# A linear-attention layer stack: the logits by 32x32 products of paired rows, the state products behind the second values

## The chip, the cores and the metric

The kernel runs on one core of one Trainium2 chip. The metric is the device time of one execution in microseconds (us). Three runs of the kernel before gave 2284.22, 2287.25 and 2287.3 us, median 2287.25. Five engines work beside each other, each through its own list of instructions in order: TensorE (PE, matrix products into PSUM), VectorE (DVE), ScalarE (ACT), GpSimd (POOL), and SyncE (SP), which here only issues DMA transfers. They wait for each other through counting semaphores.

## The reference

Two blocks work on the same input x (8 x 1024 rows of 128 numbers) after a layer normalisation without factors, and their results are added to x. One quantises its rows to 8 bits and multiplies them by an int8 matrix. The other, which has most of the work, is six layers on chunks of 256 rows:

```
q, k, v = x Wq + bq, x Wk + bk, x Wv + bv          16 heads of 8 numbers
u       = (q or k) * 8^-1/4 times omega (8 x 8)     per head
phi     = exp([u, -u] - |q or k|^2 * 0.5 * 8^-1/2) / 4   16 features per head
scores  = mask(phi(q) phi(k)^T) in chunks of 128
a       = (scores v + phi(q) state) / (scores 1 + phi(q) sum + eps)
h1      = layernorm(x + a Wo + bo);  x = layernorm(h1 + relu(h1 W1 + bf1) W2 + bf2)
```

"state" is the sum of phi(k) v^T over the chunks before. The *logits* are the arguments of exp: u, or -u, less the squares; a product of q with omega's signed columns, and a product of q's squares with a column pattern of -1.

## The kernel before, in words

The rows are cut into 16 units of 512 (4 chunks of 128). With six layers that makes 96 units of work, and a step of the main loop handles five of them at different stages: `pre` (first normalisation), `f` = step + 1 (projections, logits, features, values), `a` = step (scores, attention), `b` = step - 1 (output product, first layer norm, hidden layer) and `c` = step - 2 (second feed-forward product and norm). Every fifth step also has pieces of the quantised block. Each engine has the same loop over the steps, and inside it a fixed order written out by hand (TensorE: lines 465 to 509). All activations stay in SBUF; the DMAs are loads of x and the weights, and stores.

**TensorE's order in a step:** first scores of `a`, output product of `b`, projections of q and k of `f` (L304), second scores of `a` (L362), state products of `a` (`keys_values`, L377, into the PSUM bank B), first half of `feed_down` of `c` (L444), values of `f` (L336), both halves of the logits of `f` (L325), second half of `feed_down`, first `attend` of `a` (L395 for the state part, L404 for the scores part), transposes, two hidden products (L434), second `attend`, two more hidden products, transposes of z2 and of the attention (L428, L414).

**The logits before:** ScalarE copies q or k with its bias (`operands`, L521) and squares it (L523). A product on 32 rows holds four heads of 8; its 64 columns are their features. 32 products with 32x64 coefficients and 256 tokens run, half of them with omega on the copies (`term` 0), half with the pattern of -1 on the squares (`term` 1), which add up in PSUM. They stand in two halves, the second waiting for the first. The heads are ordered by `Q_HEADS` in the columns of Wq and Wk so that this layout comes out. Four exponentials (L534) write `feat`.

**The states:** `add_states` on VectorE reads bank B (eight additions of 128x36, L649, each waiting for the one before) and then spreads the sums into `st` (L654), which `attend` reads.

**PSUM banks:** three banks G0 to G2 go round as a ring (lines 189 to 204): a tenant waits until the third tenant before it has been read. `freed` names the signal for that.

**Width of products in `attend`:** `Step.wide` says how many of the eight groups of its state part are made by 64-token products (two) and not by 32-token ones (four); it is a number between 0 and 8 that follows the other products of the step, so that the sum of TensorE's instructions stays the same in every full step.

Of the kernel before, what the change touches and what calls it, by code (L numbers as in the profile page):

```python
# [12 lines left out]
P = 128  # L13
L = 6
# [26 lines left out]
C_SQ = C_OM + 64  # L41
C_EVEN = C_SQ + 64
# [17 lines left out]


Q_HEADS = (0, 8, 4, 12)


def build(nc, x, Wq, Wk, Wv, Wo, W1, W2, vectors, rows, bo_first, be2_last, wq_t, wscale, bias, const, out):
# [4 lines left out]
    with ExitStack() as ctx:  # L70
# [3 lines left out]
        def sem(name):  # L74
# [9 lines left out]
        om = sb("om", [P, L, 64])  # L84
# [10 lines left out]
        feat = sb("feat", [P, 2, 2, NG, T])  # L95
# [19 lines left out]
        hs = sb("hs", [P, T])  # L115
        xs = sb("xs", [P, T])
# [21 lines left out]
            projected operands_ready logits_half logits_ready features_ready q_masked v_projected v_stored  # L138
# [26 lines left out]
        class Step:  # L165


            def __init__(self, i):
                def unit(lag, end=U):
                    return i + lag if 0 <= i + lag < end else None  # L170

                self.i = i
                self.pre, self.f, self.a, self.b, self.c = unit(2, NB), unit(1), unit(0), unit(-1), unit(-2)
                self.more = self.c is not None and self.c < U - NB

                self.wide = 6 + (self.pre is not None) + 2 * (self.quant(4) is not None) - (i >= U - NB + 2)
                if i < 3:
                    self.wide = (0, 0, 6)[max(i, 0)]
                self.wide = min(self.wide, 8)
# [9 lines left out]
        freed = {"wo": ("t1_ready", 1, 1), "q": ("operands_ready", 4, 2), "k": ("operands_ready", 4, 4),  # L189
# [19 lines left out]
        def _(sp):  # L209
# [32 lines left out]
            for g in steps:  # L242
# [5 lines left out]
                if g.c is not None and g.c % NB == 0 and NB <= g.c < U - NB:  # L248
# [5 lines left out]
                    load_layer(l + 1)  # L254
                e = g.quant(0)
# [25 lines left out]
        def _(pe):  # L281
# [4 lines left out]
            def bank(what, u):  # L286
                before = tenant_before[what, u]
                if before is not None:
                    name, per, k = freed[before[0]]
                    ck.wait(name, before[1], per, k)  # L290
# [5 lines left out]
            def project(f, j):  # L296
# [7 lines left out]
                mm(bank("qk"[j], f)[:, :], weights(f, (W_Q, W_K)[j]), x_dim[:, f % NB, :], start=True, stop=True)\  # L304
                    .then_inc(s["projected"], 1)

            def logits(f, half):

                if half == 0:
                    ck.wait("operands_ready", f, 4, 4)  # L310
                    pe.wait_ge(s["om_ready"], L)
                    ck.wait("pw_ready", f - 1, 8, 8)
                else:
                    ck.wait("logits_half", f, 1, 1)
                for term in range(2):
                    for row in range(4):
                        rows4 = slice(32 * row, 32 * row + 32)
                        low = row < 2
                        X_bank = X[:, (row + 2 * half) % 4, :]
                        q_half = (0 if low else 1) ^ half  # L320

                        for j, part, at in ((0, 0 if low else 1, q_half), (1, 1 if low else 0, 1 - q_half)):
                            src = (qk, sq)[term]
                            coef = om[rows4, f // NB, :] if term == 0 else cst[rows4, C_SQ:C_SQ + 64]
                            last = mm(X_bank[64 * part:64 * part + 64, 256 * j:256 * j + 256], coef,  # L325
                                      src[rows4, j, 256 * at:256 * at + 256], start=term == 0, stop=term == 1,
                                      tile_position=(32 * row, 64 * part))
                        if term == 1 and half == 1:
                            last.then_inc(s["logits_ready"], 1)
                if half == 0:  # L330
                    last.then_inc(s["logits_half"], 1)
# [8 lines left out]
            def transpose_keys(f, g):  # L340
                ck.wait("features_ready", f, 4, 2 * g + 2)
                to = bank(("kt0", "kt1")[g], f)
                for n in range(CH):
                    last = pe.transpose(to[:, n * P:(n + 1) * P], feat[:, f % 2, 1, g, n * P:(n + 1) * P], ident)  # L344
                last.then_inc(s["k_transposed"], 1)

            def scores(a, m):
# [7 lines left out]
                for np_ in range(2):  # L355
                    n = 2 * m + np_
                    for g in range(NG):
                        for row in range(4):
                            for h in range(2):
# [3 lines left out]
                                          feat[rows4[row], a % 2, 1, g, tok], qm[rows4[row], g, :, tok], start=True, stop=True,  # L363
# [4 lines left out]
            def keys_values(a):  # L368
                ck.wait("ktok_stored", a, 2, 2)
                ck.wait("v_stored", a, 2, 2)  # L370
                ck.wait("att_ready", a - 1, 2, 2)
                for n in range(CH):
                    for g in range(NG):
                        for t in range(4):
                            head = 8 * g + 2 * t
                            at = (n * NG + g) * 4 * D1
                            last = mm(B[32 * t:32 * t + 32, at:at + 4 * D1], ktok[:, g, n * P + 32 * t:n * P + 32 * t + 32],  # L377
                                      vbd[:, a % 2, n, head:head + 2, :], start=True, stop=True, tile_position=(0, 32 * t))
                last.then_inc(s["kv_ready"], 1)

            def attend(a, m, wide):
                if m == 0:
                    ck.wait("state_ready", a, 1, 1)
                else:
                    ck.wait("att_ready", a, 2, 1)
                ck.wait("pw_ready", a, 8, 4 * m + 4)
                for cp in range(2):
                    for g in range(NG):

                        size = HC if 2 * cp + g < wide else 32  # L390
                        for t in range(P // size):
                            tok = t * size % HC
                            n = 2 * m + t * size // HC
                            at = (cp * H + 8 * g) * D1
                            mm(B[size * t:size * (t + 1), at:at + 8 * D1],  # L395
# [528 lines left out]
```

## Time and profile before

| what | us |
|---|---|
| runs, median of 3 | 2287.25 |
| the profiled execution | 2288.69 |
| its span on the core | 2286.9 |
| TensorE busy | 2209.5 (97%) |
| VectorE busy | 1719.9 (75%) |
| ScalarE busy | 1220.3 (53%) |
| GpSimd busy | 931.6 (41%) |
| logits, TensorE (L325), copies and squares | 134.6 + 123.9 |
| state products (L377) | 74.0 |

The span is from the first to the last instruction of the profiled execution. Busy times are those in which the engine works on at least one instruction; an engine that is busy most of the time and stands in most of the chain of work that ended last sets the time. The mean granted clock of TensorE is 0.997 of full speed. A float32 product is two matmul instructions in the trace, and a transpose is one. SyncE's queue (SPq) shows how long each issue of a transfer holds it.

### The profile page before, as it was taken

To read this page: it belongs to the slowest core of one execution; us is meant where nothing else is said; L and a number is where in the kernel's file an instruction comes from. 1 tells how busy PE (TensorE), PEld (TensorE's weight loads), DVE (VectorE), ACT (ScalarE), POOL (GpSimd) and SP (SyncE) were. 2 spreads that over 40 slices of the span, in tenths; PEclk is the share of its full clock that TensorE was granted. 3 is DMA by queue.
4 is the path that set the end of the run, shared out by engine and by line. 5 is a ranking of instruction groups with operands and counts; after the bars stand their busy time and mean duration, and the time that the engine had idled before them with its cause. 6 is when DMAs were issued, how large, how long until landed. Compare 5 with 4: busy or idle time off the path is not lost.

```text
span 2286.9 us, 134726 instructions
## 1 busy us (share of the span) xinstructions
PE 2209.5 (97%) x60740; PEld 1650.6 (72%) x60740; DVE 1719.9 (75%) x5548; ACT 1220.3 (53%) x2033; POOL 931.6 (41%) x1025
## 2 busy tenths in 40 slices
PE   4999999999999999999999999999999999999996
PEld 3677777777777777777777777777777777777775
DVE  3777878777777777777777777777777777777775
ACT  3455555555555555555555555555554555554542
POOL 3465655343434342424343434343434343333324
PEclk9999999999999999999999999999999999999999
DMA  3000000010000010000001000001000000101011
GB/s 77 18 13 21 18 18 13 4 35 4 13 4 13 4 35 4 13 4 13 4 9 30 13 4 13 4 9 30 13 4 13 4 13 4 31 22 32 22 32 30
DMA packets 52810, 37.59 MB, mean 16 GB/s; under 512 B 2960, under 2 KB 50704, under 8 KB 52240
## 3 DMA queue, kind: packets, MB, share of 16 engines
q1 hardware_dynamic: 52240, 28.99, 4.6%
q8 instruction: 480, 7.86, 1.5%
q14 instruction: 90, 0.74, 0.1%
HBM read 20.59 MB, written 8.39 MB: 13 GB/s over the span
## 4 chain that ended last, share of the span: by engine, by line
PE 91%; POOL 3%; issue 2%; DVE 2%; ACT 1%; DMA 0%; SPq 0%; POOLq 0%; ACTq 0%
PE G L444 16%; PE G L434 16%; PE B L404 9%; PE X L362 9%; PE X L325 9%; PE G L304 7%; PE B L395 6%; PE G L421 4%; PE G L428 4%; PE G L336 4%; PE G L344 3%; PE B L377 3%; PE G L414 2%; DVE pw L633 1%; POOL rstd L791 1%
## 5 line engine op out<-in xcount | busy, mean ns | idle before, releaser
L633 DVE TENSOR_TENSOR pw<-X,cst 128x512 f32<-128x512 f32 x768 | 474.0, 681 | 159.3 <-PE X L362 159.2
L534 ACT ACTIVATE feat<-X 128x512 f32<-128x512 f32 x384 | 198.3, 602 | 538.5 <-PE X L325 538.5
L444 PE MATMUL G<-w,relu 128*128 128x128 f32 x3072 | 393.0, 281 | 0.8 <-ACT relu L550 0.8
L434 PE MATMUL G<-h_dim,w 128*128 128x512 f32 x768 | 377.9, 614 | 9.9 <-ACT h_dim L570 1.7
L444 PEld LDWEIGHTS G<-w,relu 128*128 128x128 f32 x3072 | 357.1, 191 | 41.6 <-issue 35.8
L550 ACT ACTIVATE relu<-G,vec 128x512 f32<-128x512 f32 x384 | 264.1, 688 | 162.4 <-PE G L434 152.1
L789 POOL TENSOR_TENSOR vep<-mv,cst 128x4 f32<-128x4 f32 x224 | 46.0, 205 | 712.0 <-DVE mv L621 712.0
L625 DVE TENSOR_SCALAR z<-t,mv,rstd 128x128 f32<-128x128 f32 x768 | 213.9, 344 | 158.4 <-POOL rstd L791 158.4
L816 POOL TENSOR_TENSOR hs<-z,r 128x512 f32<-128x512 f32 x96 | 122.3, 1274 | 475.2 <-DVE z L625 475.2
L540 ACT ACTIVATE qm<-feat,cst 128x512 f32<-128x512 f32 x384 | 256.6, 725 | 0.0
L362 PEld LDWEIGHTS X<-qm,feat 32*64 32x64 f32 x12288 | 186.2, 131 | 96.4 <-DVE pw L633 75.4
L521 ACT ACTIVATE qk<-G,vec 128x512 f32<-128x512 f32 x192 | 132.2, 688 | 217.3 <-PE G L304 217.3
L404 PE MATMUL B<-vbd,pw 128*32 128x18 f32 x24576 | 245.0, 186 | 2.9 <-issue 2.9
L362 PE MATMUL X<-qm,feat 32*64 32x128 f32 x12288 | 232.8, 279 | 7.0 <-DVE pw L633 3.9
L404 PEld LDWEIGHTS B<-vbd,pw 128*32 128x32 f32 x24576 | 230.2, 109 | 12.0 <-issue 3.5
L791 POOL TENSOR_TENSOR rstd<-vep,cst 128x4 f32<-128x4 f32 x224 | 228.6, 1020 | 17.5
L434 PEld LDWEIGHTS G<-h_dim,w 128*128 128x128 f32 x768 | 130.1, 189 | 125.1 <-issue 69.9
L304 PE MATMUL G<-x_dim,w 128*128 128x512 f32 x384 | 184.4, 603 | 2.1 <-ACT x_dim L592 2.1
L395 PEld LDWEIGHTS B<-st,feat 128*64 128x64 f32 (+1 forms) x3780 | 112.3, 126 | 94.1 <-issue 74.7
L835 POOL TENSOR_TENSOR xs<-z,r 128x512 f32<-128x512 f32 x96 | 121.9, 1269 | 118.2 <-DVE z L625 118.2
L617 DVE BATCH_NORM_STATS2 stats<-t 128x6 f32<-128x128 f32 x768 | 166.6, 281 | 3.4
L649 DVE TENSOR_TENSOR cum<-cum,B 128x36 f32<-128x36 f32 x720 | 137.6, 191 | 21.3
(69 smaller groups left out, 3315.2 us busy)
## 6 DMA issues: line engine op xcount, KB each, us to landing
xin<-in_x SPq DMA_DIRECT2D x16, 256.0 KB, 4.1
xe<-in_x SPq DMA_DIRECT2D x16, 256.0 KB, 3.2
result<-res SPq DMA_DIRECT2D x16, 256.0 KB, 2.4
xin<-result SPq DMA_DIRECT2D x16, 256.0 KB, 4.1
result<-x_tok SPq DMA_DIRECT2D x16, 256.0 KB, 3.9
w<-in_W SPq DMA_DIRECT2D x12, 256.0 KB, 4.7
r<-in_rows SPq DMA_DIRECT2D x6, 448.0 KB, 3.6
w<-in_Wq SPq DMA_DIRECT2D x6, 64.0 KB, 2.2
```

The costliest lines, as they stand in the source:

```text
L304: mm(bank("qk"[j], f)[:, :], weights(f, (W_Q, W_K)[j]), x_dim[:, f % NB, :], start=True, stop=True)\
L325: last = mm(X_bank[64 * part:64 * part + 64, 256 * j:256 * j + 256], coef, src[rows4, j, 256 * at:256 * at + 256], start=term == 0, stop=t ...
L362: last = mm(X[HC * h:HC * (h + 1), row, at:at + P].rearrange("p (v t) -> p v t", v=2), feat[rows4[row], a % 2, 1, g, tok], qm[rows4[row], ...
L395: mm(B[size * t:size * (t + 1), at:at + 8 * D1], feat[:, a % 2, 0, g, n * P + HC * cp + tok:n * P + HC * cp + tok + size], st[:, 2 * n + c ...
L404: last = mm(B[32 * t:32 * t + 32, 0:2 * H * D1].rearrange("p (c h k) -> p c h k", c=2, h=H)[:, :, head, :], pw[:, m, row, at:at + 32], vbd ...
L434: mm(bank(("h0", "h1", "h2", "h3")[k], b)[:, :], weights(b, W_1 + k * P), h1_dim[:, :], start=True, stop=True)\
L444: last = mm(to[:, n * P:(n + 1) * P], relu[:, k, n * P:(n + 1) * P], weights(c, W_2 + k * P), start=(k == 0), stop=(k == FB - 1))
L540: act.activation(qm[:, g, e, :], feat[:, f % 2, 0, g, :], ACT.Copy, scale=cst[:, C_EVEN + e:C_EVEN + e + 1])\
L550: act.activation(relu[:, k, :], bank_of[("h0", "h1", "h2", "h3")[k], b][:, :], ACT.Relu, bias=vec[:, b // NB, V_BF1 + k:V_BF1 + k + 1]).th ...
L625: last = v.tensor_scalar(dst[:, n * P:(n + 1) * P], src[:, n * P:(n + 1) * P], mv[:, i, n, 0:1], rstd[:, i, n:n + 1], ALU.subtract, ALU.mult)
L633: v.tensor_tensor(pw[:, m, row, :].rearrange("p (a t) -> p a t", a=8), X[:, row, :].rearrange("p (a t) -> p a t", a=8), cst[:, C_CAUSAL:C_ ...
L791: g_.tensor_tensor(rstd[:, i, :], vep[:, i, :], pow4, ALU.pow).then_inc(s[signal], 1)
```

## The change

The logits become 16 products of 32x32 coefficients and 512 tokens. Each has a block of 32 rows in a new tensor `pairs`: 16 rows of q or k (two heads) and under them the 16 rows of their squares, so one product with omega above and -1 below gives what two added before. Since the copies and the squares are written by ScalarE on their own partitions, 32 transfers (16 rows of 512 numbers each, 32 KB) issued by SyncE set them there in every step, each batch of eight as soon as its operand is written. `logits` waits for the eight transfers of each row (`paired0` to `paired3`), rows 2 and 3 (k) first. Each exponential waits for its row alone. `feat` becomes `qf` and `kf`, and the order of heads in Wq and Wk is the natural one. The logits move behind the second half of `feed_down`.

The state products are made a step earlier, for `f` instead of `a`, behind the second `attend` (TensorE), into a bank of the ring (`kv`, between h1 and h2). The additions move to the end of VectorE's step; the spreading stays where it was (`spread_states`). `attend` uses 32-token products only, and in their place `Step.halved` splits up to four (six at the end) of the products with 512 tokens into two of 256. GpSimd's pairs of multiplication and addition work in place without the buffers `hs` and `xs`.

```diff
+                self.halved = 4 - 2 * (self.pre is not None) - 4 * (self.quant(4) is not None) + 2 * (i >= U - NB + 2)
+                self.halved = max(self.halved, 0)
...
-                            ("kt0", g.f), ("kt1", g.f), ("h0", g.b), ("h1", g.b), ("h2", g.b), ("h3", g.b),
+                            ("kt0", g.f), ("kt1", g.f), ("h0", g.b), ("h1", g.b), ("kv", g.f), ("h2", g.b), ("h3", g.b),
...
@@ SyncE, in each step ahead of the loads and stores of the quantised block
+                if g.f is not None:
+                    ck.wait("logits_ready", g.f - 1, 4, 4)
+                    for j in range(2):
+                        for term in range(2):
+                            src = (qk, sq)[term]
+                            ck.wait("operands_ready", g.f, 4, 2 * j + term + 1)
+                            for i in range(NG):
+                                row = 32 * (2 * j + i) + 16 * term
+                                for c in range(4):
+                                    at = HC * i + 16 * c
+                                    sp.dma_start(pairs[row:row + 16, c, :], src[at:at + 16, j, :])\
+                                        .then_inc(s[f"paired{2 * j + i}"], 16)
...
+            def wide(to, coef, src, halved):
+                if halved:
+                    mm(to[:, 0:T // 2], coef, src[:, 0:T // 2], start=True, stop=True)
+                    return mm(to[:, T // 2:T], coef, src[:, T // 2:T], start=True, stop=True)
+                return mm(to[:, :], coef, src, start=True, stop=True)
...
+            def logits(f):
+                if f == 0:
+                    pe.wait_ge(s["om_ready"], L + 1)
+                ck.wait("pw_ready", f - 1, 8, 8)
+                for row in (2, 3, 0, 1):
+                    rows4 = slice(32 * row, 32 * row + 32)
+                    ck.wait(f"paired{row}", f, 128, 128)
+                    for c in range(4):
+                        last = mm(X[32 * c:32 * c + 32, row, :], om[rows4, f // NB, :], pairs[rows4, c, :], start=True, stop=True,
+                                  tile_position=(32 * row, 32 * c))
+                    last.then_inc(s["logits_ready"], 1)
...
@@ TensorE's order in a step
                 if g.a is not None:
                     scores(g.a, 1)
-                    keys_values(g.a)
                 if g.c is not None:
                     feed_down(g.c, 0)
                 if g.f is not None:
                     values_in(g.f)
-                    logits(g.f, 0)
-                    logits(g.f, 1)
                 if g.c is not None:
                     feed_down(g.c, 1)
+                if g.f is not None:
+                    logits(g.f)
...
                 if g.a is not None:
-                    attend(g.a, 1, max(g.wide - 4, 0))
+                    attend(g.a, 1)
+                if g.f is not None:
+                    keys_values(g.f)
                 if g.b is not None:
-                    hidden(g.b, 2)
-                    hidden(g.b, 3)
+                    hidden(g.b, 2, g.halved > 2)
+                    hidden(g.b, 3, g.halved > 3)
...
@@ ScalarE
-                ck.wait("logits_ready", f, 4, 4)
+                row = (2, 3, 0, 1)[i]
+                dst = qf[:, f % 2, row, :] if row < 2 else kf[:, row - 2, :]
+                ck.wait("logits_ready", f, 4, i + 1)
...
@@ VectorE: one addition at the start, and the order in a step
+            v.tensor_tensor(om[:, :, :], om[:, :, :], cst[:, C_SQ:C_SQ + 32].unsqueeze(1).to_broadcast([P, L, 32]), ALU.add)\
+                .then_inc(s["om_ready"], 1)
...
                 if g.a is not None:
                     mask_scores(g.a, 1)
-                    add_states(g.a)
+                    spread_states(g.a)
...
                 if g.a is not None:
                     divide(g.a, 1)
+                if g.f is not None:
+                    add_states(g.f)
```

## Rows read from the trace of the kernel before

**Rows 1.** The page's span, busy time of each engine, and chain that ended last.

```profile
span 2286.9 us, 134726 instructions
PE 2209.5 (97%) x60740; PEld 1650.6 (72%) x60740; DVE 1719.9 (75%) x5548; ACT 1220.3 (53%) x2033; POOL 931.6 (41%) x1025
...
PE 91%; POOL 3%; issue 2%; DVE 2%; ACT 1%; DMA 0%; SPq 0%; POOLq 0%; ACTq 0%
```

**Rows 2.** Timeline of one step: start us, us, engine line operation count, idle before.

```profile
1020.56 1.88 PE L304 MATMUL G<-x_dim,w 128*128 128x512 f32 x4
...
1021.62 0.69 ACT L521 ACTIVATE qk<-G,vec 128x512 f32<-128x512 f32 x1 [2.49 <-PE G L304]
...
1022.37 1.21 PE L362 MATMUL X<-qm,feat 32*64 32x128 f32 x64
...
1023.51 0.77 PE L377 MATMUL B<-vbd,ktok 128*32 128x36 f32 x64
...
1024.21 2.05 PE L444 MATMUL G<-w,relu 128*128 128x128 f32 x16
...
1027.09 0.69 PE L325 MATMUL X<-qk,om 32*64 32x256 f32 x16
...
1028.33 0.69 PE L325 MATMUL X<-qk,om 32*64 32x256 f32 x16
...
1029.38 2.05 PE L444 MATMUL G<-w,relu 128*128 128x128 f32 x16
...
1031.37 0.72 PE L395 MATMUL B<-st,feat 128*64 128x72 f32 x16
...
1033.92 0.78 ACT L570 ACTIVATE h_dim<-G,vec 128x512 f32<-128x512 f32 x1 [1.00 <-PE G L428]
...
1034.84 1.96 PE L434 MATMUL G<-h_dim,w 128*128 128x512 f32 x4
...
1044.58 0.69 ACT L521 ACTIVATE qk<-G,vec 128x512 f32<-128x512 f32 x1 [2.11 <-PE G L304]
```

**Rows 3.** Timeline of SyncE's queue: start us, us that an issue occupies it.

```profile
461.19 0.38 SPq L263 DMA_DIRECT2D result<-res  x1
...
462.86 0.43 SPq L230 DMA_DIRECT2D w<-in_Wv  x1
463.34 0.43 SPq L231 DMA_DIRECT2D r<-in_rows  x1
...
833.07 1.94 SPq L230 DMA_DIRECT2D w<-in_Wv  x1
```

**Rows 4.** DMA issues on the page: KB each, median us from issue to landing.

```profile
w<-in_Wq SPq DMA_DIRECT2D x6, 64.0 KB, 2.2
...
wi<-in_weight_q SPq DMA_DIRECT2D x1, 16.0 KB, 2.3
```

**Rows 5.** Windows of early steps: busy time of each engine, granted clock, DMA share.

```profile
35.50:36.00 0.50, 0.00 (x0) 0.00 (x0) 0.00 (x0) 0.50 (x2) 0.00 (x0) 0.50 0.00 0
...
41.50:42.00 0.50, 0.50 (x9) 0.22 (x16) 0.00 (x0) 0.11 (x1) 0.00 (x0) 0.50 0.00 0
42.00:42.50 0.50, 0.50 (x41) 0.50 (x41) 0.00 (x0) 0.50 (x2) 0.00 (x0) 0.97 0.00 0
```

**Rows 6.** Timeline of TensorE in the same early stretch.

```profile
36.13 2.01 PE L362 MATMUL X<-qm,feat 32*64 32x128 f32 x64 [2.41 <-ACT qm L540]
38.07 3.78 PE L304 MATMUL G<-x_dim,w 128*128 128x512 f32 x4
```

**Rows 7.** Groups by line and form: count, busy us, mean ns, idle before.

```profile
L434 PE MATMUL G<-h_dim,w 128*128 128x512 f32 x768 | 377.9, 614 | 9.9 <-ACT h_dim L570 1.7
...
L649 DVE TENSOR_TENSOR cum<-cum,B 128x36 f32<-128x36 f32 x720 | 137.6, 191 | 21.3
...
L395 PE MATMUL B<-st,feat 128*64 128x72 f32 x2364 | 115.4, 234 | 1.4 <-DVE st L654 1.4
...
L395 PE MATMUL B<-st,feat 128*32 128x72 f32 x1416 | 39.2, 232 | 1.3 <-DVE st L654 1.0 <-DVE a_tok L667 0.2
```

More of the change, by code:

```diff
@@ L287, in bank @@
                 before = tenant_before[what, u]
-                if before is not None:
+                if before is not None and before[0] == "kv":
+                    ck.wait_state(before[1], state_adds(before[1]))
+                elif before is not None:
                     name, per, k = freed[before[0]]
@@ L303, in project @@
                         ck.wait("xdim_stored", f - NB, 1, 1)
[L304 to L331, printed above, removed]
+                wide(bank("qk"[j], f), weights(f, (W_Q, W_K)[j]), x_dim[:, f % NB, :], halved).then_inc(s["projected"], 1)
+            def logits(f):
[9 more added lines that the diff above has]
+                    last.then_inc(s["logits_ready"], 1)
             def values_in(f):
@@ L366, in scores, with keys_values @@
                                 last.then_inc(s["scores_ready"], 1)
[L368 to L371, printed above, removed]
+            def keys_values(f):
+                ck.wait("ktok_stored", f, 2, 2)
+                ck.wait("v_stored", f, 2, 2)
+                to = bank("kv", f)
                 for n in range(CH):
@@ L388, in attend @@
                     for g in range(NG):
[L390 to L393, printed above, removed]
+                        for t in range(4):
+                            n, i = 2 * m + t // 2, t % 2
+                            tok = n * P + HC * cp + 32 * i
                             at = (cp * H + 8 * g) * D1
-                            mm(B[size * t:size * (t + 1), at:at + 8 * D1],
-                               feat[:, a % 2, 0, g, n * P + HC * cp + tok:n * P + HC * cp + tok + size],
+                            mm(B[32 * t:32 * t + 32, at:at + 8 * D1], qf[:, a % 2, g, tok:tok + 32],
                                st[:, 2 * n + cp, g, :], start=(cp == 0 and g == 0), stop=False,
-                               tile_position=(0, size * t), skip_group_check=True)
+                               tile_position=(0, 32 * t), skip_group_check=True)
                 for head in range(H):
@@ L429, in transpose_z, with hidden @@
                 last.then_inc(s[done], 1)
-            def hidden(b, k):
+            def hidden(b, k, halved):
                 if k == 0:
                     ck.wait("h1_dim_ready", b, 1, 1)
-                mm(bank(("h0", "h1", "h2", "h3")[k], b)[:, :], weights(b, W_1 + k * P), h1_dim[:, :], start=True, stop=True)\
-                    .then_inc(s["hidden_ready"], 1)
+                wide(bank(("h0", "h1", "h2", "h3")[k], b), weights(b, W_1 + k * P), h1_dim[:, :], halved).then_inc(s["hidden_ready"], 1)
             def feed_down(c, half):
@@ L877, in constants @@
     c[:, C_STATE:C_STATE + 8 * D1] = (p[:, None] // FE == head[None, :]) / FE
-    feature = np.arange(64)
-    same = p[:, None] // D % 4 == feature[None, :] // FE
+    row, feature = p % 32, np.arange(32)
+    same = row[:, None] % 16 // D == feature[None, :] // FE
     sign = np.where(feature % FE < M, 1.0, -1.0)
-    c[:, C_OM:C_OM + 64] = same * sign[None, :] * HEAD_SCALE
-    c[:, C_SQ:C_SQ + 64] = -1.0 * same
+    c[:, C_OM:C_OM + 32] = same * (row[:, None] < 16) * sign[None, :] * HEAD_SCALE
+    c[:, C_SQ:C_SQ + 32] = -1.0 * same * (row[:, None] >= 16)
     c[:, C_EVEN] = p // FE % 2 == 0
```

100 lines of the change are left out of this document (46 added, 54 removed).

## The prediction

> **What bounds the kernel now.** I read the page first: TensorE is busy for 97% of the span and makes 91% of the chain that ended last, while DMA and SyncE's queue have 0% of that chain [rows 1]. So a change is worth what it takes from, or puts into, TensorE's own order. Next comes the timeline of one step, where the reader sees that order with hardly an idle moment. The mark I count from is t0, the end of the first copy of q (L521) on ScalarE. In the step shown, t0 is 1021.62 + 0.69 = 1022.31; in the next it is 1044.58 + 0.69 = 1045.27; a step is thus 22.96 us [rows 2]. Last I read SyncE's queue, because the change gives it work that it never had: it issues a transfer now and then, and each issue holds it for about 0.43 us [rows 3].
>
> **The logits.** Today they run from 1027.09 to 1029.38, 2.30 us, with a wait of the second half for the first in between [rows 2]. A 512-column pass takes about (1.96 - 0.61) / 3 = 0.45 us (four in 1.96, the last one 0.614 long) [rows 2, 7], and every float32 product is two passes (L434 has 384 products and 768 instructions). The 64 passes of 256 columns are therefore 64 x 0.225 = 14.4 us of streaming, and the second half does its share, 7.2, between 1028.33 and 1029.38: 1.05 us, so 6.9 of 8 possible tiles at a time. The change has 32 passes of 512 columns, the same 14.4 us, on 16 tiles. The least is two passes in a row, 0.9; if no more tiles than today run at once, 2.1. I take 1.05 to 1.1, the same efficiency on twice the tiles. Alone this would save about 1.2 us a step.
>
> **The transfers, on the path.** The squares and rows must first be set beside each other by 32 transfers of 16 rows (32 KB) in every step, all from SyncE's queue, one behind the other. In a run of issues without waits the next one starts 463.34 - 462.86 = 0.48 us after the last [rows 3]. None of the rows is an SBUF-to-SBUF transfer. The nearest are an issue that reads SBUF, 0.38 us, and one that took 1.94 [rows 3]; the 64 KB of L230 and the 448 KB of L231 hold the queue for the same 0.43, so I don't expect it to shrink with 32 KB. I take 0.475 a piece (0.42 to 0.6 is the range). For landing I take the 2.2 us from issue of a 64 KB load (16 KB took 2.3) [rows 4]; no row has SBUF on both sides, and I let it be 1.8 to 2.6.
>
> ScalarE makes the four operands 0.7 us apart, faster than eight issues (3.8 us), so only the first operand counts and the queue then runs through: issue number n starts at t0 + 0.05 + (n - 1) x 0.475. The order of issue is q, square of q, k, square of k, and the products start with rows 2 and 3, those of k, whose halves come last. Row 2 needs issues 25 to 28: its last starts at t0 + 12.9 and lands at t0 + 15.1. Row 3 needs number 32: t0 + 14.8 + 2.2 = t0 + 17.0. Rows 0 and 1 are there by then.
>
> When does TensorE arrive? Between t0 and the logits stand the second scores (to 1023.51), then feed_down 0 and the values (1024.21 to 1027.09, 2.88) and now also feed_down 1 (1029.38 to 1031.37, 1.99), with the state products (0.70) gone from here: 1023.51 + 2.88 + 1.99 = 1028.38, which is t0 + 6.1 [rows 2]. TensorE waits in order, so everything behind the logits waits too: attend, the transposes, the hidden products, and with them the next step's projection, from which the next t0 comes. The wait is from t0 + 6.1 to t0 + 15.1, then again a moment for row 3.
>
> The Trainium skill speaks against this (DMA: Bandwidth & Descriptors, section Issuing engines are not separate DMA queues): it calls the sequencer's time to start a transfer usually small beside the transfer. By that the 32 issues would not count. Here the row of 0.43 us decides against it. What the kernel would do if the rule held is the first rival below.
>
> **The clock.** After a wait of some 2.4 us behind little work TensorE's granted clock stood at 0.50 in an early step (1.2 GHz), and it came back to 2.4 GHz near 42.0, 5.9 us after TensorE had started again at 36.13 [rows 5, 6]. In that stretch the first scores took 2.01 us for 1.21 and the projection 3.78 for 1.88 [rows 2, 6]. A wait of 9 us in every step is longer, so I count on half the clock from row 2's start until t0 + 15.1 + 5.9 = t0 + 21.0. Row 2 still ends before row 3's data. The other three rows, 0.9 us, become 1.7 or 1.8: TensorE is through with the logits at E = t0 + 18.8. The remaining 2.2 us do about 1.25 us of work (ratios 1.66 and 2.0): another 0.95 lost.
>
> **From E to the next t0.** Before, it took from 1029.38 to 1045.27, 15.89 us [rows 2]. Off go 1.99 for feed_down 1. On come:
> - the state products, 1024.21 - 1023.51 = 0.70;
> - attend in 32-token products only: 64 passes of 39.2 / 1416 = 27.7 ns are 1.77 us a step, against (115.4 + 39.2) / 96 = 1.61 today [rows 7], so 0.16;
> - the hidden products in halves: eight more passes, whose weight load hides (128-column passes follow each other at 1.99 / 16 = 0.124 us, 512-column ones at 0.45, so a split costs some 0.014), 0.1; with no weight load hidden it would be up to 1.5;
> - new waits. ScalarE had 1.00 us in hand before the first h_dim [rows 2], and now starts its exponentials without feed_down 1 as cover: 0 to 1.0. The z2 transposes take the bank of the state products, so they wait for eight additions of 0.19 us, which follow the second division, against 1.96 us of hidden products [rows 2, 7]: 0 to 0.6. I take 0.5 for both.
>
> That makes 15.36, and 16.3 with the clock. VectorE's state additions move to the end of its step and the 0.19 us pieces are no more than before; GpSimd's two products write straight into their targets and are as long as before. Both are covered by the 9 us in which TensorE waits; without that cover the z2 wait above is their price. One addition of the coefficients at the start costs nothing that the first loads don't hide.
>
> **The sum.** A step becomes 18.8 + 16.3 = 35.1 us, 12.1 more. There are 96 steps with logits: 1166 us. The first two or three have less work in front of the logits, and I add 10. Against the profiled execution's span of 2286.9 this gives 3463, and 3465 with the 1.8 us around it; the profiled execution is 1.4 us above the median of the timed runs, which is nothing here.
>
> **The rivals.**
> 1. *Faster.* An issue between two SBUF places is short. It decides at (6.1 - 2.2) / 31 = 0.12 us an issue: below that row 3 is there when TensorE comes. Then the step gains 1.25 on the logits and gives back 0.26 for attend and halves and about 0.25 in waits: 0.74 x 96 = 71, so 2216 us (2190 to 2260). For it: the transfers are small, and SyncE's queue has nothing else to do in most steps. Against: the least in [rows 3] is 0.38, three times the limit. It gets 5%. The rule of the Trainium skill named above would lead here.
> 2. *The clock stays up.* Row 2's products and the transfers may leave too short a pause, or the return is quicker. Without the 0.8 and the 0.95 a step is 33.35: 3297 us. Against: the early step, where a shorter pause was enough [rows 5, 6]. 15%.
> 3. *The queue is slower.* If issues with 16 partitions on both sides take 0.58, 31 x 0.105 = 3.3 more, and if one issue a step meets a hold-up like the 1.94 one [rows 3], 1.5 more: 3465 + 4.8 x 96 = 3925. 12%.
> 4. The tiles don't run 16 at a time. That adds at most about 1.2 us a step, to 3580, and stays within my forecast.
>
> My forecast has 68%. With 0.42 an issue and 1.8 for landing it is 3270, with half of the third rival's additions 3695. The range of 3250 to 3740 takes in the second rival and leaves out the first and most of the third. Faster by over 0.2% (about what a measurement of this kernel can tell from no change) only in the first rival, 0.05; within 0.2% would need an issue time just above its limit, 0.01; slower 0.94.
>
> **What would show it.** SyncE's timeline in a step should have 32 issues about 0.475 apart over some 15 us. TensorE should stand idle for 8 to 10 us ahead of the first product of row 2, released by a DMA into the paired rows, and again briefly ahead of row 3. The granted clock should be 0.5 in the 2 us before the first attend, its mean clearly under 0.997. TensorE's busy share should fall to 70 to 75%. The chain should show SyncE's queue and DMA with a third of the span. The forecast is wrong if issues follow at 0.1 us, or if the chain has no SyncE in it; it is wrong in size if the idle time is right and the stretch from E to the next t0 isn't 16.

## The result, and the profile after

The changed kernel takes 4158.0 us (4141.47 to 4161.95, 4 runs) against 2287.28 (2284.22 to 2287.31, 4 runs) for the kernel before: a ratio of 1.8171 [1.8118, 1.8224]. The forecast had the sign and the mechanism, a queue of issues on which TensorE waits. The size was wrong: 693 us more than the 3465 forecast, and outside its range.

The page of the kernel after, its first part and the chain, where [rows 1] had TensorE at 97% of the span and 91% of the chain:

```profile
span 4139.7 us, 137601 instructions
PE 2491.9 (60%) x60680; PEld 1816.4 (44%) x60680; DVE 1680.6 (41%) x5549; ACT 1233.5 (30%) x2033; POOL 924.7 (22%) x1025
...
SPq 44%; PE 38%; issue 9%; DMA 5%; DVE 2%; ACT 2%; POOL 0%; POOLq 0%; ACTq 0%
...
pairs<-sq SPq DMA_DIRECT2D x1536, 32.0 KB, 2.0
```

SyncE's queue now makes 44% of the chain, and "issue", time for which the profile shows no wait, has grown from 2% to 9%. The last line says that a transfer lands 2.0 us after its issue.

The mark t0 (end of the first copy of q) is 2019.73 + 0.69 = 2020.42 in the step shown here. First ScalarE's row of that copy, then the timeline of SyncE's queue in the step (start, duration, line, how many):

```profile
2019.73 0.69 ACT L521 ACTIVATE qk<-G,vec 128x512 f32<-128x512 f32 x1 [2.26 <-PE G L310]
```
```profile
2020.49 5.40 SPq L260 DMA_DIRECT2D pairs<-qk  x8
2025.94 5.01 SPq L260 DMA_DIRECT2D pairs<-sq  x8
2030.99 5.01 SPq L260 DMA_DIRECT2D pairs<-qk  x8
2036.05 5.01 SPq L260 DMA_DIRECT2D pairs<-sq  x8
```

Eight issues take 5.06 us from start to start, 0.63 each; the forecast had taken 0.475 from [rows 3]. TensorE's timeline of the same stretch, with the end of the step before it, answers to [rows 2]:

```profile
2002.45 1.19 PE L396 MATMUL B<-st,qf 128*32 128x72 f32 x32
...
2009.01 1.25 PE L404 MATMUL B<-vbd,pw 128*32 128x18 f32 x126
2012.41 0.24 PE L404 MATMUL B<-vbd,pw 128*32 128x18 f32 x2 [2.15 <-issue]
...
2015.54 0.63 PE L428 MATMUL G<-cst,z 128*128 128x128 f32 x4 [0.32 <-DVE cum L651]
...
2024.40 1.95 PE L443 MATMUL G<-w,relu 128*128 128x128 f32 x16
2040.05 1.93 PE L331 MATMUL X<-pairs,om 32*32 32x512 f32 x8 [13.70 <-DMA pairs<-sq]
2042.49 1.99 PE L331 MATMUL X<-pairs,om 32*32 32x512 f32 x24 [0.51 <-DMA pairs<-sq]
```

The reader is to see two things. TensorE is through with feed_down 1 at t0 + 5.9 (forecast 6.1) and then stands idle for 13.70 us until row 2 has landed. And in the second attend it stops 126 products in, for 2.15 us, with nothing to wait for. The waits of TensorE over the whole span (us, times, longest):

```profile
PE X L331 <- DMA pairs<-sq: 1418.1, 192, 17.2
PE B L404 <- issue: 104.8, 60, 2.3
PE G L379 <- issue: 64.7, 35, 2.3
```

The first is 14.8 us in each of 96 steps. The other two are the stops with nothing to wait for, 169.5 us together, in the products of attend with the values (L404) and in the state products (L379). The granted clock by stretches, with TensorE's busy time and instructions first in each line:

```profile
2036.00:2040.00 4.00, 0.00 (x0) 0.00 (x0) 0.00 (x0) 0.00 (x0) 0.00 (x0) 0.50 0.25 55
2040.00:2044.40 4.40, 3.84 (x32) 0.49 (x32) 0.00 (x0) 0.60 (x1) 0.00 (x0) 0.50 0.11 25
2044.40:2048.00 3.60, 3.60 (x165) 3.26 (x158) 0.00 (x0) 3.28 (x6) 0.00 (x0) 0.50 0.00 0
2048.00:2050.00 2.00, 2.00 (x38) 1.74 (x29) 1.53 (x7) 0.81 (x2) 0.00 (x0) 0.81 0.03 8
```

After the idle stretch the logits and the first 4 us behind them run at 0.50, which is 1.2 GHz.

### The profile page after: what moved, and what is told of

Same layout as the page of the kernel before. It is cut to its first block, busy times and chain, and to the rows that moved or that the text cites. A ratio compares the mean times of both kernels' runs of the same rounds, so it can differ in the third digit from the quotient of the medians.

```text
span 4139.7 us, 137601 instructions
## 1 busy us (share of the span) xinstructions
PE 2491.9 (60%) x60680; PEld 1816.4 (44%) x60680; DVE 1680.6 (41%) x5549; ACT 1233.5 (30%) x2033; POOL 924.7 (22%) x1025
## 3 DMA queue, kind: packets, MB, share of 16 engines
q8 instruction: 480, 7.86, 0.8%
## 4 chain that ended last, share of the span: by engine, by line
SPq 44%; PE 38%; issue 9%; DMA 5%; DVE 2%; ACT 2%; POOL 0%; POOLq 0%; ACTq 0%
SPq L260 44%; PE B L404 6%; DMA pairs<-sq 5%; PE X L331 5%; PE B L396 4%; PE G L310 4%; PE G L308 3%; PE G L428 3%; PE G L309 3%; PE X L364 3%; PE G L421 2%; PE G L346 2%; ACT qk L521 2%; DVE cum L651 1%; PE G L379 1%
## 5 line engine op out<-in xcount | busy, mean ns | idle before, releaser
L331 PE MATMUL X<-pairs,om 32*32 32x512 f32 x3072 | 376.4, 1055 | 1418.1 <-DMA pairs<-sq 1418.1
L532 ACT ACTIVATE kf<-X 128x512 f32<-128x512 f32 x192 | 114.8, 598 | 2130.5 <-PE X L331 2130.5
L404 PE MATMUL B<-vbd,pw 128*32 128x18 f32 x24576 | 301.0, 198 | 104.8 <-issue 104.8
L404 PEld LDWEIGHTS B<-vbd,pw 128*32 128x32 f32 x24576 | 292.0, 127 | 108.7 <-issue 108.7
L538 ACT ACTIVATE qm<-qf,cst 128x512 f32<-128x512 f32 x384 | 255.9, 722 | 0.0
L364 PE MATMUL X<-qm,kf 32*64 32x128 f32 x12288 | 232.3, 278 | 3.4 <-DVE pw L634 2.4
L364 PEld LDWEIGHTS X<-qm,kf 32*64 32x64 f32 x12288 | 185.8, 131 | 86.6 <-DVE pw L634 69.1
L396 PEld LDWEIGHTS B<-st,qf 128*32 128x32 f32 x6144 | 139.0, 138 | 175.9 <-issue 175.0
L308 PE MATMUL G<-h_dim,w 128*128 128x256 f32 x596 | 198.0, 415 | 6.5 <-ACT h_dim L568 1.7
L823 POOL TENSOR_TENSOR h<-z,r 128x512 f32<-128x512 f32 x96 | 121.3, 1264 | 319.7 <-DVE z L626 319.7
L309 PE MATMUL G<-h_dim,w 128*128 128x256 f32 x596 | 182.5, 389 | 0.0
L396 PE MATMUL B<-st,qf 128*32 128x72 f32 x6144 | 181.1, 277 | 0.5 <-DVE st L658 0.5
## 6 DMA issues: line engine op xcount, KB each, us to landing
xin<-in_x SPq DMA_DIRECT2D x16, 256.0 KB, 3.9
xe<-in_x SPq DMA_DIRECT2D x16, 256.0 KB, 2.9
result<-res SPq DMA_DIRECT2D x16, 256.0 KB, 2.5
xin<-result SPq DMA_DIRECT2D x16, 256.0 KB, 2.9
result<-x_tok SPq DMA_DIRECT2D x16, 256.0 KB, 2.7
w<-in_W SPq DMA_DIRECT2D x12, 256.0 KB, 4.9
```

The lines of the kernel that those rows point to most:

```text
L308: mm(to[:, 0:T // 2], coef, src[:, 0:T // 2], start=True, stop=True)
L309: return mm(to[:, T // 2:T], coef, src[:, T // 2:T], start=True, stop=True)
L331: last = mm(X[32 * c:32 * c + 32, row, :], om[rows4, f // NB, :], pairs[rows4, c, :], start=True, stop=True, tile_position=(32 * row, 32 * c))
L364: last = mm(X[HC * h:HC * (h + 1), row, at:at + P].rearrange("p (v t) -> p v t", v=2), kf[rows4[row], g, tok], qm[rows4[row], g, :, tok], ...
L396: mm(B[32 * t:32 * t + 32, at:at + 8 * D1], qf[:, a % 2, g, tok:tok + 32], st[:, 2 * n + cp, g, :], start=(cp == 0 and g == 0), stop=False ...
L404: last = mm(B[32 * t:32 * t + 32, 0:2 * H * D1].rearrange("p (c h k) -> p c h k", c=2, h=H)[:, :, head, :], pw[:, m, row, at:at + 32], vbd ...
```

## The experiments

**1. What an issue costs.** The kernel before, with eight batches of eight transfers put ahead of its loads on SyncE's queue:

```diff
+            for k in range(8):
+                sp.dma_start(relu[16 * k:16 * k + 16, 0, :], xin[16 * (7 - k):16 * (7 - k) + 16, 0, :]).then_inc(s["mic"], 16)
...
+                sp.dma_start(relu[16 * k:16 * k + 16, 1, :], W1[0, 16 * k:16 * k + 16, :]).then_inc(s["mic"], 16)
...
```

> The kernel before, with eight batches of eight transfers put ahead of everything else on SyncE's queue, each batch awaited before the next: 16 rows of 2 KB SBUF to SBUF, DRAM to SBUF, SBUF to DRAM; 128 rows of 256 bytes SBUF to SBUF (32 KB each so far); 64 rows of 2 KB (128 KB); 16 rows of 256 bytes (4 KB); 32 rows of 2 KB to every second partition (64 KB); 32 rows of 2 KB (64 KB). Only the issue times in SyncE's timeline count. Theory (an issue between two SBUF places costs more on the queue, whatever it moves): 0.63 us apart for all SBUF-to-SBUF forms, about 0.475 with DRAM on one side. Rival 1 (few long rows are what costs): 0.63 for the 16-row forms on any side, 0.475 for 128 rows. Rival 2 (bytes back up the queue): 128 KB clearly slower than 32 KB, 4 KB clearly faster.

SyncE's queue, in the order of the batches (16 rows SBUF to SBUF; DRAM to SBUF; SBUF to DRAM; 128 rows of 256 B; 64 rows, 128 KB; 16 rows of 256 B, 4 KB; 32 rows into every second partition; 32 rows):

```profile
3.55 5.02 SPq L213 DMA_DIRECT2D relu<-xin  x8
9.98 3.60 SPq L216 DMA_DIRECT2D relu<-in_W  x8
15.06 3.57 SPq L219 DMA_DIRECT2D result<-xin  x8
19.89 5.04 SPq L222 DMA_DIRECT2D relu<-xin  x8
26.20 4.97 SPq L225 DMA_DIRECT2D relu<-xin  x8
32.95 4.97 SPq L228 DMA_DIRECT2D relu<-xin  x8
39.09 4.95 SPq L231 DMA_DIRECT2D relu<-xin  x8
45.58 4.96 SPq L234 DMA_DIRECT2D relu<-xin  x8
```

An issue with SBUF on both sides takes 0.62 to 0.63 us whether it moves 4 KB or 128 KB; one with DRAM on either side 0.45. All rows of issues that the forecast had were of the second kind.

**2. Half the issues, the same bytes.** The rows of the pairs are interleaved, q or k on even partitions and squares on odd ones, so that one transfer serves 32 rows:

```diff
-                            for i in range(NG):
-                                row = 32 * (2 * j + i) + 16 * term
-                                for c in range(4):
-                                    at = HC * i + 16 * c
-                                    sp.dma_start(pairs[row:row + 16, c, :], src[at:at + 16, j, :])\
-                                        .then_inc(s[f"paired{2 * j + i}"], 16)
+                            for c in range(4):
+                                sp.dma_start(pairs[HC * j + term:HC * j + HC:2, c, :], src[32 * c:32 * c + 32, j, :])\
+                                    .then_inc(s[f"paired{j}"], 16)
```

> The same rows and bytes by 16 transfers of 64 KB a step and not 32 of 32 KB: the heads' order in Wq and Wk and the coefficients' rows are changed so that q and its squares go to every second partition, 32 rows at a time. Theory (number of issues): the last lands near 0.05 + 15 x 0.63 + 2.0 = 11.6 us after the first operand instead of 22.1; about 1 us of this is lost because all four products' rows now start together on the slow clock: 4158 - 9.5 x 96 = 3250 us. Rival (bytes or landing limit): within 2% of 4158.

It takes 3173.7 us (3250 expected), 984 less, and the wait is 641.2 us for 1418.1: the number of issues counts, not the bytes.

**3. Two queues.** The 16 transfers of k are issued from ScalarE's queue:

```diff
-                    for j in range(2):
+                    for j in range(1):
...
+                                act.dma_start(pairs[row:row + 16, c, :], (qk, sq)[term][at:at + 16, 1, :])\
+                                    .then_inc(s[f"paired{2 + i}"], 16)
```

> The changed kernel with the 16 transfers of k and its squares issued from ScalarE's queue, behind its four operands, and the 16 of q left with SyncE. Theory (the 0.63 us are the issuing queue's own time): both run side by side, the last of k lands near 2.1 + 15 x 0.63 + 2.0 = 13.6 us after the first operand instead of 22.1, 8.4 less: 4158 - 8.4 x 96 = 3350 us. Rival (one generator serves both queues): issues on both take about 1.25 us, and the time stays within 2% of 4158.

It takes 3324.5 us. Both queues of one step, side by side:

```profile
1614.45 6.08 SPq L260 DMA_DIRECT2D pairs<-qk  x8
1620.57 5.04 SPq L260 DMA_DIRECT2D pairs<-sq  x8
```
```profile
1615.56 6.55 ACTq L562 DMA_DIRECT2D pairs<-qk  x8
1622.15 5.08 ACTq L562 DMA_DIRECT2D pairs<-sq  x8
```

They issue at the same time and each at its own pace, so the 0.63 us belongs to the queue that issues. The page "DMA: Bandwidth & Descriptors" of the Trainium skill, section "Issuing engines are not separate DMA queues", says that a second engine saves only the sequencer's time to start a transfer. The runs agree that it saves this time. That the time is usually small beside the transfer, as the section also says, does not fit these transfers: an issue takes 0.63 us beside 2.0 for landing, and 32 in a row take 20 us.

**4. The rest of the change, without its transfers.** They run for the first unit only, and the logits of all later units read that unit's rows:

```diff
-                if g.f is not None:
+                if g.f == 0:
...
-                    ck.wait(f"paired{row}", f, 128, 128)
+                    ck.wait("operands_ready", f, 4, 4)
+                    ck.wait(f"paired{row}", 0, 128, 128)
```

> The changed kernel with the 32 transfers made for the first unit alone; later units take the logits of the first one's rows (their own are left out) and wait only for their operands. Theory (the transfers' issue time is the whole loss, and the gap in front of the last products of the second attend is a wait for instructions that the new order brings and that the transfers have nothing to do with): 2287 less 71 from my sum for cheap transfers plus 1.9 x 96 = 180 for the gap, about 2395 us, with the clock at 0.99 or more. Rival (the gap comes with the idle time or the slow clock): no gap here, about 2216 us.

It takes 2498.3 us, 103 more than expected, at a mean granted clock of 0.969. So the transfers, with the clock that they cost, make about 4158 - 2498 = 1660 of the 1871 us, and the other 211 come from the rest of the change. The first rival of the prediction had this rest at 71 us faster. The waits of TensorE in this version (us, times, longest) and three lines of one step show what is there:

```profile
PE B L404 <- issue: 110.2, 95, 2.3
PE G L379 <- issue: 87.3, 44, 2.5
```
```profile
1224.80 1.33 PE L331 MATMUL X<-pairs,om 32*32 32x512 f32 x32
...
1229.56 0.38 PE L404 MATMUL B<-vbd,pw 128*32 128x18 f32 x24 [1.33 <-issue]
...
1238.37 0.32 PE L379 MATMUL G<-vbd,ktok 128*32 128x36 f32 x11 [2.24 <-issue]
```

The new logits themselves are about 1 us shorter than the old 2.30, but 197 us of stops without a wait stand in the runs of short products (L404, L379), some 2 us a step. The split into 1660 and 211 is rough: the edit gives TensorE three instructions more in each step (1283 in its trace for 1280), and by experiment 6 this moves the stops. All of them are 215 us here and 170 in the changed kernel. Without its stops this version would take about 2284 us, an estimate, as long as the kernel before; why it would not be 71 faster stays open.

**5. Is it the place of the state products?** The first idea was that the state products stand too close behind the second attend. One hidden product is put between them:

```diff
-("kt0", g.f), ("kt1", g.f), ("h0", g.b), ("h1", g.b), ("kv", g.f), ("h2", g.b), ("h3", g.b),
+("kt0", g.f), ("kt1", g.f), ("h0", g.b), ("h1", g.b), ("h2", g.b), ("kv", g.f), ("h3", g.b),
```

> The changed kernel with one edit: the state products stand behind the third hidden product and not between the second attend and it (and their bank one place later in the ring). Theory (TensorE runs through the 160 products of attend and the 32 behind them faster than its next block of instructions arrives, so it stands 2 us in the middle): the long hidden product gives the block time, the gap goes, 4158 - 1.9 x 96 = 3980 us. Rival (the gap is a wait for a bank or a signal of the state products): it moves along with them, and the time stays within 20 us of 4158.

It takes 4148.3 us, which is no change (the runs of the changed kernel lie between 4141 and 4162). The stop in attend stays (L404 100.3 us), only that at L379 falls, to 13.2. The idea fell; of its rival the time came true, but the stop in attend did not move along with the state products.

**6. Is it where TensorE's instructions are loaded?** The page counts 480 loads on the instruction queue ("q8 instruction: 480, 7.86"), 16 KB each. The trace of the kernel before has 123,052 instructions of TensorE, and from the start of one load to the start of the next come 256.0 of them on average, so a load holds 256; call these a block. Both kernels keep a step at about 1280, five blocks, and so each block ends at almost the same place of every step. If a stop stands where a block ends among short products, a shift of all ends must move the stops, and make some in the kernel before too. 33 products of four columns (132 instructions) stand at the start of both kernels and do nothing else; they take 14 us there and put TensorE's next product 6 us back (24.83 for 18.98 in the kernel before):

```diff
+            for k in range(33):
+                mm(B[:, 0:4], cst[:, C_ID:C_ID + P], cst[:, C_ID:C_ID + 4], start=True, stop=True)
```

> The kernel before, with 33 four-column products (132 TensorE instructions) once at its start and nothing else. Each step has 1280 TensorE instructions, which is five blocks of 256 as the instruction queue loads them (480 loads of 16 KB in 96 steps), so this moves the ends of the blocks by half a block in every step. Theory (TensorE stands at the end of a block that it ran through faster than the next one loads; the block that now ends inside the second attend holds nothing but its 10 ns instructions): a gap of about 2.4 us in the second attend of every step, 2287 + 2.4 x 96 = 2515 us (2430 to 2560). Rival (the gap in the changed kernel belongs to its order, its banks or its waits, not to where blocks end): within 0.5% of 2287.

> The changed kernel with the same 33 small products at the start. Theory of blocks: their ends go from 17, 273, 527, 784 and 1041 instructions behind the step's start to 143, 399, 654, 908 and 1165; the end in the state products (1041, all dense instructions before it) is gone, and the gap of 2.2 us in the second attend with it; what is left is 0.2 to 1.0 behind the first attend: 4158 - 1.3 x 96 = 4030 us. Rival (the gap belongs to the order): it stays in the second attend and the time within 20 us of 4158.

The kernel before goes to 2562.6 us, 12% longer by 33 tiny products. That is just above the range expected, and most of its 212 us of stops are not in attend, where they were expected. Its longest waits, its timeline at one stop, and the instruction queue (packets, MB, share) in the window from 1014.3 to 1014.7:

```profile
PE B L379 <- issue: 101.8, 65, 3.1
PE B L406 <- issue: 56.5, 106, 2.5
```
```profile
1014.59 0.74 PE L379 MATMUL B<-vbd,ktok 128*32 128x36 f32 x61
1017.17 0.26 PE L379 MATMUL B<-vbd,ktok 128*32 128x36 f32 x3 [1.85 <-issue]
```
```profile
q8 instruction: 1, 0.02, 20.2%
```

The kernel before has the same state products (L377) without a stop, as its group shows (busy time, mean ns, idle time before):

```profile
L377 PE MATMUL B<-vbd,ktok 128*32 128x36 f32 x6144 | 74.0, 201 | 0.0
```

The load's packet is there between 1014.3 and 1014.7, and TensorE goes on at 1017.17, 2.5 to 2.9 us later. The packed traces of all 14 kernels here show the same. Number the instructions that a trace has of TensorE from 0, in order of start, and take the number modulo 256: each of the 1218 stops without a wait (over 0.15 us; 10 of them in the kernel before) stands at 193, 194 or 195. The 742 stops of over 1 us end 2.15 to 3.22 us after the start of the last load. In none of the traces do two loads start less than 3.2 us apart. In the changed kernel 98 blocks take under 3.3 us without their stop, and 96 of them end in a stop; of the 381 that take over 3.6 us none does. In the shifted kernel before this is less clean (117 of 143, and 120 of 334), so the time of one block does not decide alone.

With the shift the changed kernel takes 4256.1 us, and not the 4030 expected: its stops went to the state products (147.5 us there and 55.1 in attend, for 64.7 and 104.8). All its stops grew from 170.5 to 231.2, which accounts for 61 of the 98 us that it lost; the rest is not explained. That ends of blocks set the stops is shown by the shift and by the places of the stops; which shift is a good one was not foretold.

**7. Transfers a step ahead.** With experiment 2's 16 transfers, the projections and the transfers are made one step earlier, and logits and state products stand where they stood before; five small products at the start set the ends of blocks:

```diff
-                self.pre, self.f, self.a, self.b, self.c = unit(2, NB), unit(1), unit(0), unit(-1), unit(-2)
+                self.pre, self.p, self.f, self.a, self.b, self.c = unit(3, NB), unit(2), unit(1), unit(0), unit(-1), unit(-2)
...
+                if g.p is not None:
+                    project(g.p, 0, g.halved > 4)
+                    project(g.p, 1, g.halved > 5)
```

> A version for gain: projections, operands and transfers one step earlier (16 transfers of 64 KB as in half_issues, from SyncE), so that a whole step lies between the transfers and the logits; the logits and the state products stand where they stood in the kernel before; five small products at the start set the ends of the instruction blocks. Theory (the transfers are only a matter of lead: 16 x 0.63 = 10 us fit into a step of 22): no wait for transfers, logits 1.3 us instead of 2.3, attend and halves 0.26 more, one more short step at the start: 2287 - 0.75 x 96 + 5 = 2220 us, clock 0.99. Rival (32x32 products or the transfers cost something even when no wait is left): at or above 2287.

> The version with the transfers a step ahead, with 56 small products at its start and not 5 (204 instructions more): the block ends of all steps go from inside each second attend's last part to its first, and to the first attend's second half. No other edit. Theory (what keeps this version above the kernel before is where its instruction blocks end, 1.6 us a step in gaps ahead of and inside dense products): the gaps go to about 0.3, 2405 - 1.3 x 96 = 2280 us or below, down to 2230 if the first attend's products also run at 10 ns again. Rival (the transfers beside them slow TensorE): the first attend stays at 1.6 us and the time above 2350.

> The same with 51 small products: block ends 20 instructions later than with 56. Theory of blocks: within 1% of that one, as no end crosses from a slow to a dense part. Rival: none of its own; a difference of more than 2% says that single places of ends matter more than the theory has it.

The first takes 2405.0 us, ratio 1.0528 [1.0496, 1.056]. TensorE waits for a transfer into the pairs in one place alone (6.4 us, at the start), and the logits take half of the old 2.30, as its timeline shows; the two longest of its other waits are stops:

```profile
1020.53 1.14 PE L328 MATMUL X<-pairs,om 32*32 32x512 f32 x32
```
```profile
PE B L401 <- issue: 99.0, 92, 3.7
PE G L440 <- issue: 46.2, 57, 2.1
```

So the transfers are hidden, and 145 of the 185 us above the 2220 expected are stops. With 56 small products it takes 2372.7 us (1.0376 [1.036, 1.0391]), not the 2280 expected: the stops fell from 152 to 66 us, but the longer start took 16 us, and both signs of the rival came, a time above 2350 and a first attend that stays at 1.64 us (experiment 8 comes back to it). With 51 it takes 2323.2 (1.0165 [1.0146, 1.0184]): twenty instructions more or less are worth 2%, where 1% was expected. With 51 TensorE's stops at L401 are down to 5.1 us, and another wait leads: pw, 58.5 us in 20 places. VectorE's timeline and SyncE's at one of these:

```profile
253.71 0.87 DVE L614 BATCH_NORM_STATS2 stats<-xe 128x6 f32<-128x128 f32 x4 [2.77 <-DMA xe<-in_x]
...
254.92 2.45 DVE L630 TENSOR_TENSOR pw<-X,cst 128x512 f32<-128x512 f32 x4
```
```profile
247.14 3.41 SPq L257 DMA_DIRECT2D pairs<-sq  x4
250.65 0.52 SPq L263 DMA_DIRECT2D xe<-in_x  x1
```

The load of xe stood behind the 16 issues on SyncE's queue, and VectorE, which works in order, held pw behind it.

**8. The load first.** It is moved ahead of the transfers; a second version has 44 small products for 51:

```diff
+                e = g.quant(0)
+                if e is not None:
+                    ck.wait("ze_ready", e - 1, 1, 1)
+                    ck.wait("x_shifted", e - 1, 1, 1)
+                    sp.dma_start(blocks(xe[:, :]), x_v[e, :, :, :]).then_inc(s["xe_loaded"], 16)
                 if g.p is not None:
...
-            for k in range(51):
+            for k in range(44):
```

> This is ahead_51 with one thing moved: SyncE issues the load of xe ahead of the step's 16 transfers, and not behind them. In ahead_51 TensorE waited 58.5 us in 20 places for pw (VectorE), and there VectorE itself had waited for xe from DMA (2.77 us in the step shown). Theory: the load stood behind 16 issues on SyncE's queue, so the wait goes with the move, to under 8 us in all, and the time falls by 50 to 2270 (2255 to 2285), just under the kernel before. Rival: VectorE's own order makes pw late in those steps (statistics of xe stand ahead of pw whether the load is there or not, 1.2 us each): then about 25 of the 58.5 stay and the time is near 2295.

> loads_first with 44 small products at the start for 51, so 28 instructions fewer, and the ends of TensorE's 256-instruction blocks stand where they stand in the kernel before, 28 instructions later in each step. Theory of block ends: the first attend took 1.43 to 1.67 us in ahead_51 against 1.27 before, because its end of a block stands differently; with before's places it comes back to about 1.3, 0.2 us a step, and the time is about 20 below loads_first, near 2250. Rival: attend in 32-token products alone, with 36 instructions more of the state in 32 pieces, is what makes it longer, and 28 instructions of shift change nothing: within 8 us of loads_first.

The first takes 2249.7 us, ratio 0.9852 [0.9836, 0.9869], a little below the range expected, and the wait for pw falls from 58.5 to 6.2; the mean granted clock rose as well, from 0.980 to 0.993. The second takes 2237.3 us, ratio 0.9795 [0.978, 0.9809]: 2.05% faster than the kernel before, the fastest here. From its timeline, the logits and the first attend of a step; then its group of attend's products (busy time, mean ns of one, idle time before), and that of the kernel before:

```profile
1022.30 1.14 PE L328 MATMUL X<-pairs,om 32*32 32x512 f32 x32
...
1025.88 1.57 PE L401 MATMUL B<-vbd,pw 128*32 128x18 f32 x128
```
```profile
L401 PE MATMUL B<-vbd,pw 128*32 128x18 f32 x24576 | 302.7, 187 | 12.9 <-issue 12.5
```
```profile
L404 PE MATMUL B<-vbd,pw 128*32 128x18 f32 x24576 | 245.0, 186 | 2.9 <-issue 2.9
```

The reason given for the last 12 us was wrong: attend did not come back to 1.27 us (1.57 in this step; 302.3 us in all with 51 small products, 302.7 with 44). Each product of attend is as long as before (187 ns for 186), and yet 128 of them take 302.7 / 192 = 1.58 us for 1.28. That is 58 us. What holds the products apart was not tried by an edit, but the traces point at the transfers, as the rival of the version with 56 small products had it. In the last kernel 172 of these groups of 128 products have no stop in them and a transfer into the pairs in flight beside them; they take 1.40 us or more each, 1.62 in the median. The three without a transfer beside them, in the last steps, take 1.27, and so do the same products in experiment 4, where there are no transfers (median of 97). Of the 12 us, 2.7 are the shorter start; up to the logits of unit 84 nothing is added, and the last twelve units with the steps behind them bring 9. The cause of these 9 stays open. The small products at the start cost time themselves: TensorE's next product stands at 30.12 in the fastest kernel and at 18.98 in the kernel before.

## Why the prediction was right in kind and wrong in size

- **The step that failed is the issue time.** "I take 0.475 a piece (0.42 to 0.6 is the range)" rested on rows with DRAM on one side. With SBUF on both it is 0.632 from issue to issue. For row 3 that is 31 x 0.157 = 4.9 us a step: it landed at t0 + 22.1 and not at t0 + 17.0, and TensorE was through with the logits at t0 + 24.0 (2044.41), not at t0 + 18.8. The third rival had the size nearly right (0.58), but with only 12%. The hold-up that it added was there in part: in 85 of the 96 steps one or another issue took over 0.9 us (36 in all over 1.5), 70 us more than without, which is 0.7 us a step for the 1.5 that it had.
- **A term was missing: stops at the ends of TensorE's blocks of instructions.** From E to the next t0 it took 2020.42 - 2002.45 = 17.97 us against 16.3; without the stop of 2.15 it is 15.8, so the items that were listed there held together. The z2 transposes' wait for the additions was 0.32 in this step (0 to 0.6 forecast) and 5.2 us in the whole span. The prediction gave attend in 32-token products and the split hidden products their streaming time alone. It did not ask which products stand at the ends of blocks in the new order.
- **The sum.** 5.2 + 1.7 = 6.9 us a step, 662 in 96 steps, explains most of the 693 between forecast and result.
- **What held:** TensorE idle behind feed_down 1, released by DMA into the pairs, and again shortly before row 3; landing, 2.0 us for 2.2; half the clock at the restart. The clock came back about 8.7 us after row 2's start and not 5.9 (0.81 between 2048 and 2050 is 0.76 us at half and 1.24 at full clock, so at 2048.8); that it cost what was forecast for it was not tried by itself. TensorE's busy share fell further than forecast, to 60% and not to 70 to 75%, because the step became longer still. The 0.7 us between the operands are the length of one; they start 0.57 to 0.59 us apart, and nothing hangs on it.
- **The rivals.** The first (an issue between SBUF places is short) falls with experiment 1, the second (the clock stays up) with the rows at 0.50. The fourth falls too: the 32 passes take 1.14 us where nothing holds them (experiments 7 and 8), for 1.05 to 1.1 forecast. So the gain that the change was able to bring in the logits is real, 1.16 us a step; it was buried under 20 us of issues on the path.

## What to carry to other kernels

Count the issues of a transfer plan, by queue and by the memories on their two sides, before its bytes; if they cannot be few, give them a step of lead, and put loads that something else awaits ahead of them on the queue. When TensorE stops with nothing to wait for in a run of short products, look at where its instructions are loaded: an edit that adds or takes away instructions anywhere in its list, even a useless product at the start, moves those places, and a comparison of two orders can be off by several per cent for that alone.

## What the runs showed of the hardware that was not expected

- An issue holds its queue for 0.62 to 0.63 us with SBUF on both sides, from 4 KB to 128 KB, and for 0.45 with DRAM on one (32 KB); ScalarE's queue has the same pace (5.08 us for eight).
- TensorE's instructions come in loads of 16 KB, 256 at a time, and every stop without a wait in these traces stands at one place of a block (number 193 to 195 modulo 256). 132 more at the start of an otherwise unchanged kernel made it 275 us slower (2562.6 for 2287.3), and three lengths of such a start on one kernel gave 2405.0, 2372.7 and 2323.2 us.
- The 128 short products of an attend take 1.27 us with no transfer into the pairs in flight and 1.62 (median) with one, in the fastest kernel. This is read from its trace alone; no edit tried it.
